# Summing SSM states with an f32 identity matmul instead of transposes, and turning the gated result afterwards

### What is the reference?

```python
def _ssm_forward(hidden_states, z, in_proj_w, conv_w, conv_b, x_proj_w, dt_proj_w, dt_proj_b, A_log, D):
    x = jnp.einsum('ed,bld->bel', in_proj_w, hidden_states)
    ...                                    # causal convolution with 4 taps, giving xc
    u = jax.nn.silu(xc + conv_b[None, :, None])
    x_dbl = jnp.einsum('ke,bel->bkl', x_proj_w, u)
    dt_lo, Bm, Cm = x_dbl[:, :DR], x_dbl[:, DR:DR + DS], x_dbl[:, DR + DS:]
    delta = jax.nn.softplus(jnp.einsum('er,brl->bel', dt_proj_w, dt_lo) + dt_proj_b[None, :, None])
    A = -jnp.exp(A_log)

    def step(state, xs):
        d_t, B_t, C_t, u_t = xs
        dA = jnp.exp(d_t[..., None] * A)
        state = state * dA + (d_t * u_t)[..., None] * B_t[:, None, :]
        y_t = jnp.einsum('ben,bn->be', state, C_t)
        return (state, y_t)
    ...
    y = y + D[None, :, None] * u
    y = y * jax.nn.silu(z)
    return jnp.swapaxes(y, 1, 2)

# x: (B, L, DI); z of the SSM is the layernorm of x
x = x + ssm(ctx_1024, layernorm(x), ...)
x = x + ffn(layernorm(x), ...)             # bit_linear(silu(bit_linear(x)) * bit_linear(x))
```

### What was edited?

- Each unit's product is added to `ysum` by one f32 matmul with the identity as weights, 512 columns wide, so `ysum` keeps channels on the partitions and is `[P, EH, W]`.
- D*u is added by a matmul whose weights are a diagonal matrix of D (`skip_weights`), made once on GpSimd.
- silu(z) is made by ScalarE straight from x, with the layernorm's scale and shift as per-partition operands (`silu_of_z`). The VectorE normalisation of x, and the transposes of z, go. x keeps its tile layout of 128 tokens by 256 channels; the tile index is used as (sequence, channel half), as in the kernel's z, where a sequence's (256, 256) block is read without being turned.
- The gated y (`gated`) is turned back by `turn_y` in TensorE, after the gate, and `add_x` on VectorE adds x from PSUM for both groups. GpSimd no longer adds x.
- The split of C into bf16 parts has fewer steps, and its last two stand after the first scan. ScalarE's second `taps` evacuation stands later.
- Some pieces of work move by one to two units. The 20 `warm` matmuls become 6 and 14, with `turn_y(1, ...)` between them.

```diff
-PE_Z, ACT_Z = (10, 11, 34, 36), (37, 38)
+PE_Y, DVE_Y = 35, 36
 PE_PROJ, ACT_U, ACT_PROJ = 11, 14, 14
...
 DVE_CLIP = (32, 34, 39)
-DVE_GATED, DVE_STATS, DVE_INPUT = 33, 35, 37
-POOL_SKIP, POOL_X1, POOL_RSTD, POOL_X1B = 9, 18, 19, 21
-ACT_RND, POOL_PARTS = 40, 20
-PE_COLS, ACT_COLS = 38, 41
-PE_GATE, ACT_GATE = (39, 44, 51, 53), (44, 47, 56, 58)
+DVE_GATED, DVE_STATS, DVE_INPUT = 33, 37, 39
+POOL_RSTD, POOL_X1B = 20, 22
+ACT_RND, POOL_PARTS = 42, 21
+PE_COLS, ACT_COLS = 40, 43
+PE_GATE, ACT_GATE = (41, 44, 51, 53), (45, 47, 56, 58)
 PE_VAL, DVE_VAL, DVE_VAL2 = (45, 48, 59, 60), (46, 48, 60, 62), (47, 49, 61, 62)
 ACT_QUANT, PE_TURN, ACT_TURN = (52, 54, 65, 68), (49, 54, 65), (53, 61, 67)
 PE_OUT, DVE_OUT = (50, 58, 67), (51, 60)
 POOL_C = (17, 21, 24, 26, 28)
 POOL_WAIT, SUM_WAIT = 3, 6
-TURNS, WARM = (6, 6), (20, 3)
+TURNS, WARM = (6, 6), (6, 14, 3)
...
     first = ["inp", "ctx0", "conv0", "xin", "xproj", "dtw", "xc00", "conv1", "proj0", "pre00", "pre01", "ctx1"]
-    scans = ["xc10", "xc11", "z0", "z1", "proj1", "wsum", "pre10", "pre11"]
-    scans += [f"w{m}{k}" for m in "gvo" for k in range(4)] + ["z2", "z3"]
+    scans = ["xc10", "xc11", "proj1", "wsum", "pre10", "pre11"]
+    scans += [f"w{m}{k}" for m in "gvo" for k in range(4)]
     def tile(g, t, *kinds):
         names = {"gate": [f"gate{g}{t}{c}" for c in range(CH)], "val": [f"val{g}{t}{c}" for c in range(CH)],
                  "turn": [f"gt{g}{t}{k}" for k in range(CH)], "out": [f"out{g}{t}"]}
         return sum((names[kind] for kind in kinds), [])
-    scans += ["q00", "q01", "acol00"] + tile(0, 0, "gate") + tile(0, 1, "gate")
+    scans += ["y00", "y01", "q00", "q01", "acol00"] + tile(0, 0, "gate") + tile(0, 1, "gate")
     scans += tile(0, 0, "val") + tile(0, 1, "val") + tile(0, 0, "turn", "out")
     scans += tile(0, 2, "gate") + tile(0, 3, "gate") + tile(0, 1, "turn", "out")
     scans += tile(0, 2, "val") + tile(0, 3, "val") + tile(0, 2, "turn", "out")
-    last = ["q10"]
+    last = ["y10", "y11", "q10"]
     for t in range(GT):
...
         aneg = sb("aneg", [P, EH, NS])
-        skip = sb("skip", [P, G, EH, W])
+        skip = sb("skip", [P, EH, P])
         drive = sb("drive", [P, NDR, EH, W])
...
         nv = sb("nv", [P, 2, B * LB])
+        shift = sb("shift", [P, B * LB])
         xhat = sb("xhat", [P, B * LB, DI])
-        szT = sb("szT", [P, G, GT, DI])
+        gated = sb("gated", [P, G, EH, W])
...
-            def skip_terms(g):
+            def skip_weights():
+                pool.wait_ge(s_ident, 1)
                 for eh in range(EH):
-                    wait_u(pool, g, eh)
-                    nc.gpsimd.tensor_scalar(skip[:, g, eh], u[:, g, eh], dskip[:, eh:eh + 1], 1.0,
-                                            ALU.mult, ALU.mult).then_inc(s_skip, 1)
+                    last = nc.gpsimd.tensor_scalar(skip[:, eh], ident[:], dskip[:, eh:eh + 1], 1.0, ALU.mult, ALU.mult)
+                last.then_inc(s_skip, 1)
             def rstd(k):
                 t0, t1 = ((0, B * LB), (0, GT), (0, LB), (LB, GT))[k]
                 pool.wait_ge(s_var, k + 1)
                 link(nc.gpsimd.tensor_scalar(nv[:, 0, t0:t1], mv[:, t0:t1, 1], 1.0, EPS, ALU.mult, ALU.add))
-                nc.gpsimd.tensor_tensor(nv[:, 1, t0:t1], nv[:, 0, t0:t1], half[:, t0:t1], ALU.pow).then_inc(s_rstd, 1)
+                power = nc.gpsimd.tensor_tensor(nv[:, 1, t0:t1], nv[:, 0, t0:t1], half[:, t0:t1], ALU.pow)
+                if k:
+                    power.then_inc(s_rstd, 1)
+                    return
+                link(power)
+                link(nc.gpsimd.tensor_scalar(shift[:], mv[:, :, 0], -1.0, 1.0, ALU.mult, ALU.mult))
+                nc.gpsimd.tensor_tensor(shift[:], shift[:], nv[:, 1], ALU.mult).then_inc(s_rstd, 1)
...
+            pool.wait_ge(s_small, 16 * 4)
+            skip_weights()
+            split_biases()
             rstd(0)
-            pool.wait_ge(s_small, 16 * 4)
-            skip_terms(0)
-            split_biases()
...
                                         ALU.mult).then_inc(s_poolw, 1)
-            def add_x(g):
-                pool.wait_ge(s_gated, g + 1)
-                n = GT if g == 0 else LB
-                v = x1[:, 0:n].rearrange("p t e -> p (t e)")
-                nc.gpsimd.tensor_tensor(v, v, x_in[:, g * GT:g * GT + n].rearrange("p t e -> p (t e)"),
-                                        ALU.add).then_inc(s_half[0] if g else s_x1, 1)
...
                         weigh(m - POOL_WAIT)
-                    if m == POOL_SKIP:
-                        skip_terms(1)
                     if m in POOL_SOFTPLUS:
                         softplus(POOL_SOFTPLUS.index(m))
-                    if m == POOL_X1:
-                        add_x(0)
                     if m == POOL_RSTD:
                         rstd(1)
                     if m == POOL_PARTS:
                         ffn_scale_parts(0, 0)
                     if m == POOL_X1B:
                         residual(0)
-            add_x(1)
             rstd(2)
...
-            def gates(k, func):
-                t = wait_full(act, f"z{k}")
-                g, b = divmod(k, BG)
-                release(nc.scalar.activation(szT[:, g, b * LB:(b + 1) * LB].rearrange("p c e -> p (c e)"), t[:],
-                                             func), f"z{k}")
+            def silu_of_z(g):
+                act.wait_ge(s_rstd, 1)
+                for t in range(GT):
+                    b, eh = divmod(t, EH)
+                    c = g * GT + t
+                    last = nc.scalar.activation(gated[:, g, eh, b * L:(b + 1) * L], x_in[:, c], ACT.Silu,
+                                                bias=shift[:, c:c + 1], scale=nv[:, 1, c:c + 1])
+                last.then_inc(s_silu_z, 1)
...
             nc.scalar.preload_act_table_set("natural_log_exp_and_others")
-            taps(1)
             projections(0)
             softplus_parts(0, 0)
             softplus_parts(0, 1)
             link(nc.scalar.activation(aneg[:], alog[:], ACT.Exp))
             link(nc.scalar.activation(aneg[:], aneg[:], ACT.Copy, scale=-1.0))
+            taps(1)
             for i in range(ACT_QUANT[-1] + 1):
...
                     channels(1)
-                    gates(0, ACT.Silu)
-                    gates(1, ACT.Silu)
+                    silu_of_z(0)
                     nc.scalar.preload_act_table_set("natural_log_exp_and_others")
...
                     else:
-                        if t == 1:
-                            wait_read(act, "z2")
-                            wait_read(act, "z3")
-                            z = szT[:, 1].rearrange("p t e -> p (t e)")
-                            nc.scalar.activation(z, z, ACT.Silu).then_inc(s_z1, 1)
                         late_silu(0, t - 1)
                         ffn_gate(0, t, ACT.Silu)
+                        if t == 1:
+                            silu_of_z(1)
                         nc.scalar.preload_act_table_set("natural_log_exp_and_others")
...
-            def split_c(g):
+            def split_c_high(g):
                 wait_read(dve, f"proj{g}")
                 dve.wait_ge(s_const, 1)
-                link(nc.vector.tensor_copy(split_hi[:], proj[:]))
-                nc.vector.tensor_copy(cparts[32:64, g], split_hi[32:64])
-                link(nc.vector.tensor_tensor(proj[64:CROW], proj[64:CROW], split_hi[64:CROW], ALU.subtract))
-                link(nc.vector.tensor_copy(split_mid[64:CROW], proj[64:CROW]))
-                nc.vector.tensor_copy(cparts[64:96, g], split_mid[64:96])
-                link(nc.vector.tensor_tensor(proj[96:CROW], proj[96:CROW], split_mid[96:CROW], ALU.subtract))
+                link(nc.vector.tensor_copy(cparts[:, g], proj[:]))
+                link(nc.vector.tensor_tensor(proj[64:CROW], proj[64:CROW], cparts[64:CROW, g], ALU.subtract))
+                link(nc.vector.tensor_copy(cparts[64:CROW, g], proj[64:CROW]))
+            def split_c_low(g):
+                link(nc.vector.tensor_tensor(proj[96:CROW], proj[96:CROW], cparts[96:CROW, g], ALU.subtract))
                 nc.vector.tensor_copy(cparts[96:CROW, g], proj[96:CROW]).then_inc(s_cparts, 1)
...
-            def gate_and_add(g):
-                dve.wait_ge(s_ysum, UNITS * (g + 1))
-                if g == 0:
-                    for b in range(BG):
-                        wait_read(dve, f"z{b}")
-                else:
-                    dve.wait_ge(s_z1, 1)
-                flat = lambda v: v.rearrange("p t e -> p (t e)")
-                if g == 0:
-                    nc.vector.tensor_tensor(flat(x1), flat(ysum[:]), flat(szT[:, g]), ALU.mult).then_inc(s_gated, 1)
-                    return
-                dve.wait_ge(s_x1b, g)
-                halves = [slice(b * LB, (b + 1) * LB) for b in range(BG)]
-                for b in halves:
-                    nc.vector.tensor_tensor(flat(x1[:, b]), flat(ysum[:, b]), flat(szT[:, g, b]),
+            def gate(g):
+                dve.wait_ge(s_silu_z, g + 1)
```

(140 more changed lines are left out.)

### What does the profiler show before the change?

How to read it: one execution, slowest core, us unless ns; L and a number is a source line. 1 busy time by engine, 2 the same in 40 slices (tenths; PEclk the granted TensorE clock), 3 DMA queues, 4 the chain that set the end, 5 groups by cost and what they waited for, 6 DMA issues and landing times. The chain is left out here.

```text
span 236.8 us, 2422 instructions
## 1 busy us (share of the span) xinstructions
PE 154.9 (65%) x711; PEld 97.4 (41%) x711; DVE 208.4 (88%) x296; ACT 129.2 (55%) x197; POOL 139.2 (59%) x127
## 2 busy tenths in 40 slices
PE   7981175573982574777500795656947868899984
PEld 6430122332741463666400651623336256444452
DVE  3899999999879999999999989999959997949671
ACT  2677781225579845097410699346775021666773
POOL 5046797444744999277685999997386201483000
PEclk9995569596595555589955599597795965999998
DMA  5994822202110402302021020113000000000002
GB/s 138 255 289 159 293 96 89 91 0 89 67 34 0 134 0 89 136 1 89 0 89 44 0 91 0 58 75 125 31 3 0 22 0 0 0 26 0 22 24 69
DMA packets 11971, 16.15 MB, mean 68 GB/s; under 512 B 3388, under 2 KB 8932, under 8 KB 11958
## 3 DMA queue, kind: packets, MB, share of 16 engines
q1 hardware_dynamic: 11958, 15.99, 20.4%
HBM read 14.80 MB, written 1.19 MB: 68 GB/s over the span
## 5 line engine op out<-in xcount | busy, mean ns | idle before, releaser
L493 POOL TENSOR_TENSOR drive<-du,b_wide 128x1024 f32<-128x1024 f32 x31 | 80.4, 2608 | 20.0 <-DVE state L900 14.1
L1158 PE MATMUL ysum<-ident,wstate 128*128 128x128 f32 x216 | 43.4, 353 | 8.0 <-DVE wstate L910 8.0
L1179 PE MATMUL cwide<-cparts,sel 128*128 128x512 bf16 x27 | 13.8, 511 | 49.0 <-DVE wstate L910 47.8
L1158 PEld LDWEIGHTS ysum<-ident,wstate 128*128 128x128 f32 x216 | 35.9, 185 | 15.7 <-DVE wstate L910 10.0
L900 DVE TENSOR_TENSOR_SCAN state<-decay_sb,drive 128x512 f32<-128x512 f32 x22 | 39.9, 1812 | 0.2 <-issue 0.2
L910 DVE TENSOR_TENSOR wstate<-state,cwide 128x512 f32<-128x512 f32 x54 | 35.5, 659 | 3.9 <-issue 3.3
L900 DVE TENSOR_TENSOR_SCAN state<-decay,drive 128x512 f32<-128x512 f32 x32 | 38.5, 1208 | 0.0
L655 ACT ACTIVATE decay<-delta,aneg 128x510 f32<-128x510 f32 x38 | 25.5, 683 | 11.9 <-DVE state L900 10.6
L655 ACT ACTIVATE decay_sb<-delta,aneg 128x510 f32<-128x510 f32 x26 | 18.6, 715 | 18.3 <-DVE state L900 12.7
L1179 PEld LDWEIGHTS cwide<-cparts,sel 128*128 128x128 bf16 x27 | 2.9, 106 | 59.1 <-DVE wstate L910 55.8
L1244 PE MATMUL work<-ternary,qT 128*128 128x512 bf16 x46 | 14.8, 409 | 4.6 <-DVE wtap L993 2.3
(11 more groups left out here) (184 smaller groups left out, 328.6 us busy)
## 6 DMA issues: line engine op xcount, KB each, us to landing
b_wide<-bc_rows SPq DMA_DIRECT2D x16, 512.0 KB, 3.6
c_wide<-bc_rows SPq DMA_DIRECT2D x5, 256.0 KB, 3.4
x_in<-in_x SPq DMA_DIRECT2D x2, 512.0 KB, 5.0
wstage<-in_L_ffn_gate_w SPq DMA_DIRECT2D x1, 1024.0 KB, 8.3
wstage<-in_L_ffn_val_w SPq DMA_DIRECT2D x1, 1024.0 KB, 10.7
wstage<-in_L_ffn_out_w SPq DMA_DIRECT2D x1, 1024.0 KB, 8.5
ctx_in<-in_ctx SPq DMA_DIRECT2D x2, 256.0 KB, 4.4
out<-wtap SPq DMA_DIRECT2D x4, 128.0 KB, 1.7
```

What stands on the lines that cost most here:

```text
L493: nc.gpsimd.tensor_tensor(drive[:, m % NDR], du[:, m // NS], rows.unsqueeze(1).to_broadcast([P, EH, W]), ALU.mult).then_inc(s_drive, 1)
L1158: last = nc.tensor.matmul(ysum[:, k, eh * P:(eh + 1) * P], lhsT=src[:, k * P:(k + 1) * P], rhs=ident[:], start=start and k % LB == 0, stop ...
L1179: nc.tensor.matmul(cwide[:], lhsT=sel[:, m % NS], rhs=cparts[:, m // NS], start=True, stop=True).then_inc(s_cwide, 1)
```

### What were the times without the change?

| what | value |
|---|---|
| time, median of 2 runs | 240.33 us (237.67 and 243.0) |
| the profiled execution | 238.59 us, span 236.8 us, mean granted clock 0.76 |
| busy VectorE (DVE) | 208.4 us, 88% |
| busy TensorE (PE) | 154.9 us, 65%; weight loads 97.4 us |
| busy GpSimd (POOL) | 139.2 us, 59% |
| busy ScalarE (ACT) | 129.2 us, 55% |
| first scan starts, last state product ends | 26.67 us, 198.14 us |
| stretch 30 to 45 us: DVE, PE, POOL busy, granted clock | 15.00, 8.04, 10.72 us, 0.73 |
| stretch 75 to 90 us: DVE, PE, POOL busy, granted clock | 15.00, 10.23, 15.00 us, 0.50 |
| stretch 150 to 165 us: DVE, PE, POOL busy, granted clock | 14.65, 11.25, 13.86 us, 0.76 |
| the 20 `warm` matmuls (L1299) | start at 202.92 us, 4.48 us |
| D*u of group 0 on GpSimd (L437), two tiles | 1.91 us |
| x added for group 0 on GpSimd (L511), 1024 wide | 2.37 us |

### Faster or slower?

The kernel now needs 1.2% more time.

| | before | changed |
|---|---|---|
| median | 238.83 us (10 runs) | 241.64 us (11 runs) |
| ratio of changed to before | | 1.0119, 95% interval 1.0074 to 1.0163 |
| profiled execution, its span | 238.59 us, 236.8 us | 243.29 us, 241.5 us |
| mean granted clock in it | 0.76 | 0.865 |

The change makes the kernel 1.2% slower. The ratios in this document leave out executions over 1.5% above the fastest of their kernel, and the profiled one of the changed kernel is such a slower one (the others had spans of 237.2 to 241.4 us).

A forecast was written before the change was run, and what follows sets the result against it. VectorE was taken to bound the kernel from first scan (26.67 us) to last state product (198.14 us). Terms -7 - 1.5 - 1 + 1.4 + 2 + 4 gave about -2 us: 237 us, between 229 and 246.

The forecast's parts named there:

- the normalisations that leave VectorE: On VectorE, eight normalisations of x (10.2 us, some 3 us work and 7 us stretching) go; 7 us credited.
- the earlier first scan: The split of C loses steps and two move behind the first scan, so scans start about 1.5 us sooner.
- a lighter GpSimd: GpSimd loses group 1's D*u and the addition of x, about 4 us, of which 1 us is credited.
- part of the 10.2 us would move to the scans: Scans reading SBUF stretch beside GpSimd (1812 ns mean), taking over part of the normalisations' stretching; hence 7 us credited.
- the charge for TensorE's longer sums: On TensorE, a sum costs about 0.85 us more at half clock; 2 us charged for late spreads and FFN products.
- TensorE's clock would rise: More TensorE activity should bring a higher clock, which may give back one or two us more.
- the additions of x: VectorE gains the additions of x for group 0, charged at 1.4 us.
- The tail: Behind the last scan, gated y's turn waits behind FFN products, then six warm matmuls, turns and additions; 4 us charged.

### Why was the prediction wrong in its direction?

The forecast was about 2 us faster, 237 us. The kernel became 1.2% slower, 241.64 us against 238.83 us. The time lay inside the range of 229 to 246 us and within 2% of before, but on the other side.

**The main cause.** The change won its time in group 0 and then paid more for it, in two places of TensorE's in-order program. (1) In group 1, whose scans run beside the FFN of group 0, the longer f32 sums stand ahead of FFN products, of the spreads of C and of what GpSimd waits for. With half of the columns of group 1's sums left out the changed kernel fell from 1.0119 to 0.9998 of the time before, which is 2.9 us. (2) Behind the last scan the turn of the gated y stood behind an FFN output product and six unused matmuls. With that order alone put right it fell to 0.9969, which is 3.6 us. With both it fell to 0.9691 (0.9606 to 0.9777) by the two fastest of four executions, and to 0.980 by the median of all four. Each of the two alone is as large as the whole loss of 1.2%.

Scans are counted here as units 0 to 63; unit 32 is the first of group 1.

**The gain in group 0 came, but 2.3 us smaller than credited.** The prediction credited 7 us for the normalisations that leave VectorE, 1.5 us for the earlier first scan and 1 us for a lighter GpSimd, 9.5 us in all. The trace has the changed kernel 7.2 us ahead at the first scan of group 1. The normalisations were sized about right: the kernel before without them, and nothing else changed, was 8.2 us ahead there, and took 0.9728 of its time, which is 6.5 us less. It was also right that part of the 10.2 us would move to the scans. With the normalisations alone removed, the scans that read two SBUF operands went from 1812 to 1923 ns in the mean, 2.4 us for the 22 of them; in the changed kernel they took 1770 ns in one execution and 1854 ns in a second one. The other two credits, 2.5 us, did not show: the whole change was 1.0 us less ahead than the missing normalisations alone.

**A step behind the first scan was missed, but it cost little.** The first scan did start 1.58 us sooner. But the two steps of the split of C that were moved behind it ran beside GpSimd's first drives and took 2.73 and 2.45 us, so the third scan (unit 2) started 1.61 us later than before. On the kernel before, the first of these steps took 0.85 us in the mean. In another execution, with every sum halved, that step began 0.14 us ahead of GpSimd's instruction and took 0.73 us; unit 2 then started at 33.34 us in place of 35.34 us, but unit 4 at 38.89 us against 38.98 us, because the scan between them then took 3.34 us in place of 1.38 us. Timeline of the changed kernel:

```profile
26.18 7.58 POOL L495 TENSOR_TENSOR drive<-du,b_wide 128x1024 f32<-128x1024 f32 x3
26.34 2.73 DVE L856 TENSOR_TENSOR proj<-proj,cparts 32x512 f32<-32x512 f32 x1
...
29.10 2.45 DVE L857 CAST cparts<-proj 32x512 bf16<-32x512 f32 x1
```

and of the one with every sum halved:

```profile
26.32 0.73 DVE L856 TENSOR_TENSOR proj<-proj,cparts 32x512 f32<-32x512 f32 x1
26.46 10.85 POOL L495 TENSOR_TENSOR drive<-du,b_wide 128x1024 f32<-128x1024 f32 x4
27.09 2.46 DVE L857 CAST cparts<-proj 32x512 bf16<-32x512 f32 x1
```

VectorE's scans show the same stretching: with the decay in PSUM none of the 32 into the plain state buffers took over 1.224 us, with the decay in SBUF they took 1.192 to 3.340 us. The Trainium skill, page "SBUF — State Buffer", section "SBUF: two separate sides", says that a VectorE operation with two SBUF inputs and a GpSimd operation that reads SBUF exclude each other for a whole instruction. The trace agrees, with 1.224 us against up to 3.340 us.

**The step that failed is the charge for TensorE's longer sums.** The prediction put 2 us on it, because VectorE bounds the scans and TensorE's clock would rise. That held for group 0: with the sums halved there as well, the start of group 1 did not move earlier. In group 1 it failed. The whole lead was lost there, 7.6 us from unit 32 to unit 62 in one run and 6.5 us in a second one of the same scans, where the prediction allowed 3.4 us (these 2 us and 1.4 us for the additions of x). With half of the columns left out in group 1, the lead at unit 62 was 5.0 us in one run and 8.3 us in another, so 5 to 8 us at the scans hung on the sums' length. From unit 40 to unit 62 the kernels with whole sums lost 5.2 and 6.4 us; those with halved ones lost 0.7 us and won 0.9 us. In the kernel's time less of this shows, 2.9 us: the tail was longer behind the halved sums, and the profiled run of the changed kernel was 1.65 us above its median. The clock did rise, from 0.76 to 0.865 in the profiled runs, but the sums' busy time grew all the same, from 51.2 to 75.3 us. TensorE's own share of busy time (72%) hid this: what counts is what stands behind a sum in its order.

Two f32 sums took 1.88 us at the full clock in the changed kernel's trace, with 0.43 us from record to record and two records for one matmul, so 0.86 us for a sum. The 20 unused bf16 matmuls of the kernel before, also 512 columns, took 4.48 us, 0.22 us each. The ratio is 3.8. The Trainium skill, page "FP8 and Floating Point Precision", section "TensorE Precision Notes", gives four passes for true f32; the trace agrees.

**The tail was sized about right, but its second part was not seen.** The prediction charged 4 us, as the turn of the gated y would stand behind FFN products and six unused matmuls. The trace shows 3.2 us more between the last product of states and the statistics (7.15 against 3.97 us), and 1.1 us more from there to the first pair of FFN value products. The latter comes of a TensorE that idled 3.06 us and then took 1.12 us for four turns that it otherwise did in 0.66 us.

The parts make up the whole of the profiled runs: 7.2 us won ahead of group 1, 7.6 us lost in it, 3.2 and 1.1 us lost in the tail, which is 4.7 us more, as their spans have it (241.5 against 236.8 us).

**What stays open.** The sums' length does not explain by itself all that was lost in group 1. On the kernel before, doubled sums in group 1 cost 1.0%, 2.4 us, near the charge of 2 us, and moved only unit 56; the losses from unit 40 to 48, 2.2 and 2.6 us in the two runs with whole sums and 0.3 us with halved ones, did not come there. So they need the long sums and something else of the change. In group 1 of the changed kernel the FFN of group 0 also stands one to two units later, and ScalarE and VectorE have new work (silu of x took 2.06 us between two FFN steps, where one activation took 1.06 us before; two additions of x took 1.29 us). Those parts were not tried one by one. Between units 36 and 40 2.6 us were lost in one run and 0.4 us in another of the same scans; a wait of 2.08 us for the turn of group 0's y was in the first alone, and why is not shown. And the wait at unit 56 took 2.2 us of the lead also where only the normalisations had been removed.

### What carries over to other kernels?

A lead won in an early stage is kept only if no later stage waits for the work that paid for it. When an operation off the bottleneck gets longer, look not at its engine's busy share but at what stands behind it in that engine's order, stage by stage. When a result has to pass once more through an in-order engine at a serial point, put that step ahead of everything there that is not needed yet, and let filler work come last: here that order alone was worth 1.5%.

### What did the runs show of the hardware that was not expected?

- It matters how close to the next real work the unused matmuls end. In the changed kernel four turns took 1.12 us behind 3.06 us of idle time; with the filler ending 0.89 us ahead they took 0.66 us. The granted clock was 0.50 from 211 to 213 us in the one and 1.00 throughout from 198 to 216 us in the other.
- With less TensorE work its clock was lower in one run, and a later serial stretch longer. With group 1's sums halved the granted clock was 0.50 from 187 to 196 us, where the changed kernel had 1.00 (192 to 201 us); eight turns took 1.91 us in place of 1.04 us, and the tail was 8.0 us against 7.15 us.
- Which of VectorE and GpSimd started first went with 2 us. A VectorE subtraction of 32x512 that began 0.16 us behind an instruction of GpSimd took 2.73 us; the same one took 0.73 us where it began 0.14 us ahead of it.
